# Two transformer layers on one core: another order in the top-k cross-attention, transposes by tile, and a block's end worked off by tile into the next attention

### Which function is being tuned?

```python
x = x + _L1_xattn_ref(_layernorm(x), ctx_768, ...)   # stages d2 and d3
x = x + _L1_attn_ref(_layernorm(x), ...)             # stage e
x = x + _L1_ffn_ref(_layernorm(x), ...)              # stage f
...
def _L1_xattn_ref(x_text, x_vision, ...):            # 4 heads of 32, 1601 context rows
    scores = einsum('bthd,bghd->bhtg', Q, K) / sqrt(32), masked
    topv, topi = top_k(scores, 32)
    attn = zeros_like(scores).at[..., topi].set(softmax(topv))
    c_t = (attn.mean(axis=1) @ (x_vision @ Wv)) * text_mask
    x = layernorm(x_text); x = x * (1 + mod_gate * scale_in) + mod_gate * shift_in
    y = s4d(x, ...)                                  # causal convolution, 64 taps
    y = y * (1 + mod_gate * scale_out) + mod_gate * shift_out
    xt = x_text + y
    xt = xt + gelu(layernorm(xt) @ W1 + b1) @ W2 + b2
    return layernorm(xt) * g_norm_out + b_norm_out
```

### What was edited?

- Stage d2: TensorE's loop becomes average(b), blend(b), score(b + 2), keys(b + 3), with keys(2) ahead of the loop. ScalarE takes the second half of the exponentials of batch b first, then the keys, shares and mean, then the first half of the exponentials of batch b + 1, the mix and the scores of batch b + 2. The loads of the turned context are issued one batch earlier.
- Stages b, c, f and d3: each transpose of a normalized tile waits for that tile alone.
- The end of d3: the four tiles pass through addition, two normalizations and addition to x one behind the other, from the first tile whose MLP sum is ready; b_norm_out is added to x beforehand; stage e finds x normalized, and its weights are loaded into the space of d3's first MLP weight, once that has been used.

The diff, cut to its core; what is left out are the same edits in another place (the test on `normed` around stage e's other loads, the wait by tile in c and ahead of d3's first transposes) and declarations.

```diff
@@ -1096,11 +1096,16 @@
+    normed = ahead is not None
     with Stage(nc, name) as s:
-        w = s.sb("w", [P, KD, NPROJ * P])
-        wv = s.sb("wv", [P, KD, v_cols])
-        wo = s.sb("wo", [P, KD, D])
-        norm = Norm(s)
+        if normed:
+            w, wv, wo = ahead.w, ahead.wv, ahead.wo
+        else:
+            w = s.sb("w", [P, KD, NPROJ * P])
+            wv = s.sb("wv", [P, KD, v_cols])
+            wo = s.sb("wo", [P, KD, D])
+        norm = None if normed else Norm(s)
...
@@ -1152,7 +1160,8 @@
                 sp.dma_start(bias_o[:], rows(d[bias_dram + "_o"])).then_inc(side_in, 16)
-            sp.dma_start(wo[:], d[wo_dram]).then_inc(o_in, 16)
+            if not normed:
+                sp.dma_start(wo[:], d[wo_dram]).then_inc(o_in, 16)
             sp.wait_ge(v_ready, 1)
...
@@ -1299,8 +1311,9 @@
         def _(pe):
-            pe.wait_ge(norm.normed, NT)
             for t in range(NT):
+                if not normed:
+                    pe.wait_ge(norm.normed, t + 1)
                 for k in range(KD):
...
@@ -2620,11 +2633,12 @@
             load_turned(3)
+            load_turned(4)
...
                 load_context(b)
-                if b + 2 < NB:
-                    load_turned(b + 2)
+                if b + 3 < NB:
+                    load_turned(b + 3)
             early.load(sp, d)
...
@@ -2780,18 +2794,20 @@
             act.wait_ge(stack_ready, 2)
+            exponentials(0, 0)
+            put_keys(2)
             for b in range(NB):
-                exponentials(b, 0)
-                if b >= 1:
-                    put_mix(b - 1)
-                if b + 2 < NB:
+                exponentials(b, 1)
+                if 1 <= b and b + 2 < NB:
                     put_keys(b + 2)
-                exponentials(b, 1)
-                if b + 2 < NB:
-                    put_scores(b + 2)
                 if b < NB - 1:
...
                 put_mean(b)
+                if b < NB - 1:
+                    exponentials(b + 1, 0)
+                    put_mix(b)
+                if b + 2 < NB:
+                    put_scores(b + 2)
             put_mix(NB - 1)
...
@@ -2887,13 +2903,15 @@
             score(1)
+            keys(2)
             pe.wait_ge(stack_ready, 2)
             for b in range(NB):
-                if b + 2 < NB:
-                    keys(b + 2)
-                    score(b + 2)
                 average(b)
                 blend(b)
+                if b + 2 < NB:
+                    score(b + 2)
+                if b + 3 < NB:
+                    keys(b + 3)
...
@@ -2917,7 +2935,25 @@
-def film_and_mlp(g, early):
+class Ahead:
+    def __init__(self, s):
+        self.room = s.sb("room", [P, KD * 2048])
+        self.w = self.room[:, 0:KD * 10 * P].rearrange("p (k n) -> p k n", k=KD)
+        self.wo = self.room[:, KD * 10 * P:KD * 14 * P].rearrange("p (k n) -> p k n", k=KD)
+        self.wv = self.room[:, KD * 14 * P:KD * 14 * P + KD * 32].rearrange("p (k n) -> p k n", k=KD)
+        self.qk_in, self.v_in, self.o_in = s.sem("qk_in"), s.sem("v_in"), s.sem("o_in")
+    def load(self, sp, d):
+        for h in (slice(0, KD // 2), slice(KD // 2, KD)):
+            sp.dma_start(self.w[:, h, :], d["L1_attn_qk"][:, h, :]).then_inc(self.qk_in, 16)
+        sp.dma_start(self.wv, d["L1_attn_wv"]).then_inc(self.v_in, 16)
+        sp.dma_start(self.wo, d["L1_attn_wo"]).then_inc(self.o_in, 16)
+def film_and_mlp(g, early, ahead):
...
@@ -2931,7 +2967,7 @@
         w_out_film = s.sb("w_out_film", [P, KD, 2 * D])
-        w_wide = s.sb("w_wide", [P, KD, F])
+        w_wide = ahead.room[:].rearrange("p (k n) -> p k n", k=KD)
         w_down0 = s.sb("w_down0", [P, KD, D])
...
@@ -2977,6 +3020,8 @@
                 sp.dma_start(w_down[q], d["L1_xattn_W2"][:, q * KD:(q + 1) * KD, :]).then_inc(down_in[q], 16)
+            sp.wait_ge(ring_full, R_WIDE + FC)
+            ahead.load(sp, d)
...
@@ -3093,17 +3138,43 @@
             own.wait()
-            dve.wait_ge(y_full, 4)
             for t in range(NT):
-                own.did(dve.tensor_tensor(xt[:, t, :], xt[:, t, :], y[t][:], ALU.add))
-            own.wait()
-            norm.on_vector(dve, xt, g.hn, 2)
-            for t in range(NT):
-                own.did(dve.tensor_tensor(g.hn[:, t, :], g.hn[:, t, :], long["g_norm_out"][:], ALU.mult))
                 own.did(dve.tensor_tensor(g.x[:, t, :], g.x[:, t, :], long["b_norm_out"][:], ALU.add))
             own.wait()
-            for t in range(NT):
-                own.did(dve.tensor_tensor(g.x[:, t, :], g.x[:, t, :], g.hn[:, t, :], ALU.add))
+            def measure(i, t, src):
+                own.did(dve.bn_stats(end_stats[:, i, t, :], src))
+                own.wait()
+                dve.bn_aggr(end_mv[:, i, t, :], end_stats[:, i, t, :]).then_inc(end_measured, 1)
+            def normalize(i, t, src, dst):
+                dve.wait_ge(end_rooted, ROOTS.index((i, t)) + 1)
+                own.did(dve.reciprocal(end_rstd[:, i, t:t + 1], end_rstd[:, i, t:t + 1]))
+                own.wait()
+                own.did(dve.tensor_scalar(dst, src, end_mv[:, i, t, 0:1], end_rstd[:, i, t:t + 1], ALU.subtract, ALU.mult))
+                own.wait()
+            def add_hidden(t):
+                dve.wait_ge(y_full, t + 1)
+                own.did(dve.tensor_tensor(xt[:, t, :], xt[:, t, :], y[t][:], ALU.add))
+                own.wait()
+                measure(0, t, xt[:, t, :])
+            def end_tile(t):
+                normalize(0, t, xt[:, t, :], xt[:, t, :])
+                own.did(dve.tensor_tensor(xt[:, t, :], xt[:, t, :], long["g_norm_out"][:], ALU.mult))
+                own.wait()
+                own.did(dve.tensor_tensor(g.x[:, t, :], g.x[:, t, :], xt[:, t, :], ALU.add))
+                own.wait()
+                measure(1, t, g.x[:, t, :])
+            for i in range(NT + 2):
+                if i < NT:
+                    add_hidden(i)
+                if 0 <= i - 1 < NT:
+                    end_tile(i - 1)
+                if 0 <= i - 2 < NT:
+                    normalize(1, i - 2, g.x[:, i - 2, :], g.hn[:, i - 2, :])
...
@@ -3154,7 +3225,9 @@
                                bias=vecs["b1"][:, m:m + 1]).then_inc(ring_out, 1)
-            norm.on_scalar(act, g.eps[:], 2)
+            for n, (i, t) in enumerate(ROOTS):
+                act.wait_ge(end_measured, n + 1)
+                act.activation(end_rstd[:, i, t:t + 1], end_mv[:, i, t, 1:2], ACT.Sqrt, bias=g.eps[:]).then_inc(end_rooted, 1)
...
@@ -3202,8 +3275,8 @@
                 last.then_inc(turned_full, 1)
-            pe.wait_ge(norm.normed, 2 * NT)
             for t in range(NT):
+                pe.wait_ge(norm.normed, NT + t + 1)
                 for k in range(KD):
...
@@ -3224,7 +3297,8 @@
                                          start=(m == 0), stop=(m == FC - 1))
-                last.then_inc(y_full, 1)
+                    if q == 3:
+                        last.then_inc(y_full, 1)
...
@@ -3290,10 +3364,11 @@
                 xattn1_context(g, early)
-                film_and_mlp(g, early)
-        if 4 in stages:
-            causal_attention(g, "e", "L1_attn_qk", 1, True, "L1_attn_wv", 32, "L1_attn_wo", None,
-                             1.0 / float(np.sqrt(32.0)))
+                with Stage(nc, "h") as s2:
+                    ahead = Ahead(s2)
+                    film_and_mlp(g, early, ahead)
+                    causal_attention(g, "e", "L1_attn_qk", 1, True, "L1_attn_wv", 32, "L1_attn_wo", None,
+                                     1.0 / float(np.sqrt(32.0)), ahead)
         if 5 in stages:
```

More of the change, by code:

```diff
@@ L1088, in _, with causal_attention @@
             output_tokens(PAIRS - 1)
-def causal_attention(g, name, w_dram, n_k, rope, v_dram, v_cols, wo_dram, bias_dram, scale):
+def causal_attention(g, name, w_dram, n_k, rope, v_dram, v_cols, wo_dram, bias_dram, scale, ahead=None):
     nc, d = g.nc, g.dram
@@ L1126, in causal_attention @@
         ring = [s.ps(f"ring{i}", [P, 4, P]) for i in range(4)]
-        qk_in, v_in, o_in, side_in = s.sem("qk_in"), s.sem("v_in"), s.sem("o_in"), s.sem("side_in")
+        side_in = s.sem("side_in")
+        qk_in, v_in, o_in = (ahead.qk_in, ahead.v_in, ahead.o_in) if normed else (s.sem("qk_in"), s.sem("v_in"),
+                                                                                  s.sem("o_in"))
         zeroed, mask_made, rows_made = s.sem("zeroed"), s.sem("mask_made"), s.sem("rows_made")
@@ L1146, in _ @@
         def _(sp):
-            sp.dma_start(w[:, 0:KD // 2, :], d[w_dram][:, 0:KD // 2, :]).then_inc(qk_in, 16)
+            if not normed:
+                sp.dma_start(w[:, 0:KD // 2, :], d[w_dram][:, 0:KD // 2, :]).then_inc(qk_in, 16)
             if rope:
@@ L1179, in _ @@
             own = Steps(dve, dve_own)
-            norm.on_vector(dve, g.x, g.hn)
+            if not normed:
+                norm.on_vector(dve, g.x, g.hn)
             dve.wait_ge(side_in, SIDE_IN)
@@ L1264, in _ @@
         def _(act):
```

(15 more changed lines are left out.)

### What does the profiler show before the change?

How to read it: one execution, slowest core, us unless ns; L and a number is a source line. 1 busy time by engine, 2 the same in 40 slices (tenths; PEclk the granted TensorE clock), 3 DMA queues, 4 the chain that set the end, 5 groups by cost and what they waited for, 6 DMA issues and landing times. The chain is left out here.

```text
span 2464.5 us, 27034 instructions
## 1 busy us (share of the span) xinstructions
PE 2212.8 (90%) x10178; PEld 1333.9 (54%) x10178; DVE 1062.0 (43%) x2105; ACT 739.5 (30%) x1480; POOL 464.7 (19%) x535
## 2 busy tenths in 40 slices
PE   7989999999999986899999978887994968799999
PEld 3545555555555533444444435555452435699998
DVE  5465654655655124100000169778595034422120
ACT  2344444444544212211111143443280111111111
POOL 0000000000000010489986112112080000000010
PEclk9999999999999998899999986786896988899999
DMA  6102122122121321888887372431410010556662
GB/s 204 39 21 78 49 69 77 43 73 79 36 78 48 109 77 40 317 312 310 315 311 294 128 248 80 160 120 55 172 46 0 0 70 3 227 219 260 226 234 74
DMA packets 131282, 326.68 MB, mean 133 GB/s; under 512 B 39841, under 2 KB 89153, under 8 KB 111570
## 3 DMA queue, kind: packets, MB, share of 16 engines
q1 hardware_dynamic: 99440, 297.20, 33.6%
q10 hardware_dynamic: 29010, 19.16, 2.5%
q0 software_dynamic: 2704, 8.59, 1.0%
HBM read 302.89 MB, written 20.91 MB: 131 GB/s over the span
## 5 line engine op out<-in xcount | busy, mean ns | idle before, releaser
L874 PE MATMUL a_mix<-a_xn,a_probs_T 128*128 128x384 f32 (+1 forms) x832 | 313.1, 493 | 15.1 <-issue 10.2
L803 PE MATMUL a_sc<-a_wk_centred,a_ctx_T 128*128 128x512 f32 x624 | 288.3, 599 | 4.9 <-DVE a_wk_centred L552 2.6
L874 PEld LDWEIGHTS a_mix<-a_xn,a_probs_T 128*128 128x128 f32 (+1 forms) x832 | 145.8, 191 | 120.6 <-issue 73.0
L1830 PE MATMUL c_gate_up<-c_w_wide,c_h_rows 128*128 128x512 f32 x480 | 210.9, 592 | 0.0
L803 PEld LDWEIGHTS a_sc<-a_wk_centred,a_ctx_T 128*128 128x128 f32 x624 | 117.7, 192 | 129.4 <-issue 105.0
L1734 DVE TENSOR_TENSOR c_hidden<-c_silu,c_gate_up 128x512 f32<-128x512 f32 x38 | 26.1, 688 | 365.5 <-PE c_gate_up L1830 354.1
L1830 PEld LDWEIGHTS c_gate_up<-c_w_wide,c_h_rows 128*128 128x128 f32 x480 | 90.2, 190 | 108.0 <-issue 108.0
L2290 PE MATMUL f_ring<-f_picked_T,f_w 128*128 128x160 f32 x1024 | 143.5, 300 | 0.0
L2305 PE MATMUL f_ring<-f_hidden,f_w 128*128 128x160 f32 x1024 | 141.4, 300 | 0.4 <-ACT f_hidden L2179 0.4
L2290 PEld LDWEIGHTS f_ring<-f_picked_T,f_w 128*128 128x128 f32 x1024 | 139.9, 190 | 0.2
L2305 PEld LDWEIGHTS f_ring<-f_hidden,f_w 128*128 128x128 f32 x1024 | 139.3, 190 | 0.9 <-ACT f_hidden L2179 0.6
(11 more groups left out here) (525 smaller groups left out, 3508.3 us busy)
## 6 DMA issues: line engine op xcount, KB each, us to landing
c_w_wide<-in_L_ffn_W SPq DMA_DIRECT2D x68, 1024.0 KB, 6.9
f_w<-in_L_ffn_W SPq DMA_DIRECT2D x32, 2048.0 KB, 8.5
c_w_down<-in_L_ffn_W SPq DMA_DIRECT2D x34, 1024.0 KB, 7.2
a_ctx_T<-in_ctx_T SPq DMA_DIRECT2D x48, 384.0 KB, 3.5
a_xn<-in_ctx SPq DMA_DIRECT2D x24, 768.0 KB, 7.1
d_context_T<-in_ctx_T SPq DMA_DIRECT2D x24, 768.0 KB, 10.7
d_context<-in_ctx SPq DMA_DIRECT2D x8, 2304.0 KB
mixed_context<-a_mixed_T ACTq DMA_DIRECT2D x84, 64.0 KB, 1.8
```

The costliest lines, as they stand in the source:

```text
L803: last = pe.matmul(key_bank(b, t), ctx_T[:, n % AHEAD, k, cols], wk_centred[:, k, :], start=(k == 0), stop=(k == KC - 1))
L874: ins = pe.matmul(mix[:, 0:DC], probs_T[0:m, t, p * P:(p + 1) * P], xn[0:m, b % 2, t, :], start=(t == 0), stop=(t == CT - 1))
L1830: last = pe.matmul(gate_up[2 * (u % 2) + part][:], h[:, k, :], w_wide[:, i % WIDE_RING, k, :], start=(k == 0), stop=(k == KD - 1))
```

### What were the times without the change?

| | before |
|---|---|
| median of 3 runs | 2467.47 us (2466.85 to 2469.83) |
| the profiled execution | 2466.18 us, span 2464.5 us |
| TensorE busy (matmuls) | 2212.8 us, 90% |
| VectorE busy | 1062.0 us, 43% |
| ScalarE busy | 739.5 us, 30% |
| GpSimd busy | 464.7 us, 19% |
| mean granted TensorE clock | 0.931 |

### Did it help?

Faster: a run takes 1.3% less time than it did.

| | before | after |
|---|---|---|
| median (runs) | 2467.16 us (2465.91 to 2469.83, 4) | 2436.36 us (2433.62 to 2439.25, 4) |
| ratio, 95% interval | | 0.9874 [0.9857, 0.9891] |
| span of the profiled execution | 2464.5 us | 2435.6 us |
| mean granted TensorE clock | 0.931 | 0.940 |

A forecast was written before the change was run, and what follows sets the result against it. VectorE's selection should set the top-k stage's pace; gains of 10 us there, 5 at the block's end and 4 from transposes sum to 19 us, so 2448 us, range 2438 to 2459 us.

The forecast's parts named there:

- The wait of 30.2 us goes: Top-k stage: taking the second half of the exponentials at once removes VectorE's waits for them, some 7.3 us per reciprocal.
- A new loop closes over average, blend and scores, and takes 16 to 26 us of it back: Top-k stage: scores of b + 2 behind batch b's average and blend, 32.5 to 34 us a batch; net gain 10 us.
- The case of VectorE alone setting 30 us a batch: Top-k stage: if averages and scores run at full clock more often, VectorE alone sets 30 us a batch.
- 1.5 us from the reciprocal to the average: Top-k stage: part of the new loop's sum, 1.5 us from a batch's reciprocal to its first average.
- At the block's end the transposes start 4 us earlier: Block's end: VectorE's chain by tile ends near 2017 us, transposes start 4 us earlier; with the weights' 1.1 us, 5 us.
- the head start of the chain: Block's end: working by tile, VectorE's chain starts some 5 us earlier, losing 2.4 us of additions made beforehand.
- Transposes from the first normalized tile give 1.4 us in three stages: Normalized-tile transposes start about 1.4 us earlier; carries through in three stages, not where weights arrive last: 4 us.

### Why was the prediction right in direction and too small?

The main cause of the measured 30.8 us is ScalarE's order in the top-k stage. In the kernel before, ScalarE reached the second half of the exponentials of a batch late, and VectorE, which does the selection and bounds the stage, waited 30.2 us in all for them. With only ScalarE's order changed and TensorE's left as it was the kernel took 2442.45 us, 24.0 us less than the 2466.44 us of the kernel before beside it; with all of the top-k stage's new order and nothing else 2443.19 us.

- *The wait of 30.2 us goes.* Right: it is gone from the trace. This was the prediction's first step.
- *A new loop closes over average, blend and scores, and takes 16 to 26 us of it back.* This is the step that failed. The loop exists, but it costs 4.5 us: 1.3 to 1.7 us in every second batch, where 2.7 to 4.3 us in each of six batches had been forecast. One reason is the average. I had taken 10.95 us for it in every batch, as each one in the trace of before had. That was no property of the instructions: all eight ran there at a granted clock of 0.50, that is 1.2 GHz. In the changed kernel half of the averages in the middle of the stage follow a gap of 0.8 us in TensorE's work and take 5.8 us at 1.00 (2.4 GHz), and only those behind a gap of 4.4 us take 10.9. The loop regulates itself: a late batch makes TensorE's gap short, the average then is fast, the next scores come in time, TensorE waits, and the average after that is slow. So three batches are late and not six. The other reason is the loop's length: with a slow average in it, it takes 31.5 to 31.9 us, not 32.5 to 34, against 30.1 us of VectorE's own (29.8 in the prediction). With the gaps filled by added products the averages of five batches in a row took 5.7 to 5.8 us, and the stage was 3.4 us shorter. The term was 10 us and measured 26.2.
- *The case of VectorE alone setting 30 us a batch is the edge of the range.* It was the likely one. The edge was also drawn too near: with all of the 30.2 us gained, the prediction's own sum gives about 2428 us, not 2438.
- *1.5 us from the reciprocal to the average.* The figure was TensorE's idle time ahead of the average in the trace of before, not the distance from the reciprocal, which was 5.6 us there. In the changed kernel the distance is 1.3 us in a late batch and 0.8 us in the others (reciprocal at 1545.3, average at 1546.2), so the sum had 0.2 to 0.7 us a batch too much.
- *At the block's end the transposes start 4 us earlier.* TensorE's gap shrank from 22.2 to 14.1 us, 8.1 us. Right in kind; the mis-sized term is the head start of the chain, forecast at 5 us. I counted one matmul for each product, 0.43 us, and so 5 us for three tiles; the trace has two for each (32 for the 16 products of the last quarter, in 13.9 us), so a tile comes every 3.4 us, and VectorE's first addition started 10.2 us before the last product ended. From there to the transposes the chain takes 24.3 us where it took 22.1, which leaves the 8.1. With everything but the top-k order the kernel was 10.6 us faster than before.
- *Transposes from the first normalized tile give 1.4 us in three stages.* TensorE's wait became 1.3 to 1.4 us shorter at three seams (7.8 to 6.4, 7.1 to 5.7 and 6.2 to 4.9 us) and 0.7 at the last. At the first two it doesn't carry through, so most of this term of 4 us failed. The expert stage of the first layer, which starts with such a seam, took 439.9 to 440.4 us in the five executions with the new transposes and 440.0 to 440.2 in the three with the old ones: its first product behind them came out slower, 7.0 us where it was 4.3 to 4.6, and the next still waited for its weights, 1.7 to 2.3 us instead of 3.0 to 3.1. The attention ahead of it took 93.7 to 95.7 us with them and 94.9 to 95.2 without. At the third seam, ahead of the MLP, the products behind it do start 1.3 us earlier in the stage. Together the stretches ahead of the top-k stage are no shorter in the changed kernel (1419.9 against 1419.3 us).
- *What wasn't foreseen:* the prediction had no term for the second attention, and it became 6.1 us longer, 93.0 against 86.9 us, with the same products on TensorE. TensorE ran its first transposes at 0.50 (0.57 before), its first projections at 0.68 (1.00 before) and the start of its output product at 0.50 (1.00 before). With TensorE kept busy until the block's end the start ran at 1.00 and the stage took 89.7 us. So without the gap ahead the start's share, 3.3 us, goes. But the gap alone doesn't decide: in the kernel with the top-k order put back, which has the same code from the modulation stage on and the same gap of 14.1 us, the projections ran at 1.00 and the stage took 87.7 us. The two low starts also come one without the other, behind the old gap of 22.2 us: with ScalarE's order alone the projections began at 0.57 and the output product at 1.00 (88.7 us), with the top-k order alone it was 1.00 and 0.66 (88.6 us). The Trainium skill says (TensorE: Matmul & The Clock Gate, Part 1: The HAM clock gate) that the throttled state is the default and activity releases it, and that the moment depends on where the work falls against a monitor that runs freely. The 87.7 us beside 93.0 for the same instructions, and the 86.9, 88.7 and 88.6 us of the three kernels with the old block's end, agree with that; that three executions of two kernels, their attention begun at 1985.2 to 1989.2 us, all gave 93.0 is not explained by it. What fixes the moment stays open.

The balance, in the profiled spans: 19 us were forecast; the top-k stage gave 26.2, 16.2 more than its 10; the stretch from the MLP's normalization to the next attention's first transposes gave 9.7 instead of 6.3 (5 for the block's end, 1.3 for the seam in it); the attention took 6.1 back; the rest, forecast at 2.7, came out at -0.9. That is 28.9 us.

### What carries over to other kernels?

A duration of TensorE read from a trace belongs to the clock of its stretch: before a loop is summed up from such rows, look at the granted clock beside them, and if the change moves the gaps ahead of them, do the sum with the value at 1.00 too and ask which turns of the loop would still stand behind a gap. Here it was every second one. Where a bounding engine waits for a helper engine, look first at what stands ahead of the awaited work in that helper's own program; changing the order of that one engine was worth as much as changing three. And count the matmuls of a product in the rows before turning products into time. A shorter wait ahead of one product counts only if what follows neither runs slower for it nor waits for something else.

### What did the runs show of the hardware that was not expected?

- 52 f32 matmuls of 64 columns (26 products, two each), each with a weight load of 128x128: 5.8 us at granted clock 1.00, 10.9 us at 0.50. Although the weight loads are as busy as the matmuls (5.73 of 5.80 us and 10.78 of 10.90), the whole follows the clock.
- In the changed kernel and in those made from it, averages at 1.00 stood behind gaps of TensorE of 1.2 us or less, averages at 0.50 behind one of 4.4 us or more. The nearest gap isn't all: in the kernel before it was 1.5 to 1.7 us in the middle of the stage, with one of 2.9 us in the scores just ahead of it, and the averages ran at 0.50. In the kernel with ScalarE's order alone a gap of 1.2 us, with one of 2.8 to 3.0 us some 7 us ahead of it, gave 5.8 us (1.00), and gaps of 1.45 to 1.7 us lengths between, 9.1 to 10.4 us (0.53 to 0.61). What decides was not found.
- Added products whose results are thrown away made a stage shorter, twice: by 3.4 us (top-k stage) and by 3.3 us (second attention), in one profiled execution each. Neither was clear of the variation in the kernel's total.
- TensorE's same products of the second attention took 86.9 to 93.0 us, and the low clock at the start of the projections, of the output product, of both or of neither was the visible difference.
- Products of 8 columns behind the transposes of the first layer's expert stage took 7.0 us in five executions that reached them 1.4 us earlier in the stage, and 4.3 to 4.6 us in three that didn't.
